# A two-layer GATv2 kernel: sixteen nodes in a row per partition in the node pass, index work woven into it, the backward walk over z written out

## Chip, cores and metric

The kernel runs on one core of one Trainium2 chip. The metric is the device time of one execution in microseconds (us), taken as the median of several runs. TensorE is called PE below, VectorE DVE, ScalarE ACT, GpSimd POOL and SyncE SP, as in the profile.

## What is computed

100,000 nodes with 64 features each, 50,000 edges sorted by target node, 32 features per edge. The nodes are layer-normed and clipped at zero, two graph attention layers (GATv2) follow, and the input is added back. Every node also has a loop edge to itself, whose features are the mean of those of its incoming edges.

```python
def _gatv2(x, src, dst, eattr, W, b, We, att, bias, n_nodes):
    xl = x @ W + b
    m = _leaky(xl[src] + xl[dst] + eattr @ We)
    logits = m @ att
    mx = jax.ops.segment_max(logits, dst, num_segments=n_nodes)
    e = jnp.exp(logits - mx[dst])
    denom = jax.ops.segment_sum(e, dst, num_segments=n_nodes)
    alpha = e / denom[dst]
    out = jax.ops.segment_sum(xl[src] * alpha[:, None], dst, num_segments=n_nodes)
    return out + bias
...
deg = jax.ops.segment_sum(jnp.ones_like(dst, dtype=edge_attr.dtype), dst, num_segments=n)
loop_attr = jax.ops.segment_sum(edge_attr, dst, num_segments=n) / jnp.maximum(deg, 1.0)[:, None]
...
h = _gatv2(x, src_a, dst_a, ea_a, W1, b1, We1, att1, bias1, n)
action_logits = _gatv2(h, src_a, dst_a, ea_a, W2, b2, We2, att2, bias2, n)
...
h = jnp.maximum(_layernorm(x, axis=-1), 0.0)
x = x + _L0_gnn_ref(h, edge_index, edge_attr_32, ...)
```

## The kernel before

Edges lie in 128 partitions of C = 392, cut into U = 49 turns of T = 8 a partition. The program has these stages, one after another.

1. **Setup.** Indices, weights, and a count by matmul of how many edges end in which node (`marks`, `count`), from which every node gets the place of its z (`gmap`).
2. **Node pass.** 49 turns of 2,048 nodes. SP loads x (`load_dense`, L360) into one of XN = 8 slots. DVE takes the statistics of two turns at a time, called a pair here (`node_stats`, L911), and works out mean and deviation in a chain of small steps (`norm_chain`, L934 to L975). The steps of that chain are woven with those of `out_dense` (L985, adds z to x for the output) and `dst_stats` (L900, statistics of gathered rows): `weave` takes one step of each in turn. ACT normalises (L1322), PE turns and multiplies, ACT copies out (L1343, L1335). SP saves the node rows of 129 numbers into `table` (`save_nodes`, L381), gathered rows (`save_fetched`, L368) and the output rows (`save_out`, L397). All of SP's steps stand in one queue in a fixed order, so that each wait holds back all that is behind it: in step k, save_nodes(k-1), then a wait for the landing of save_out(k-4), load_dense(k+4), save_fetched(k), save_out(k-3). A turn here is two blocks of 1,024 nodes, so that a partition has eight neighbouring nodes from each block, and each stream has two transfers a turn. POOL gathers x rows of the edges' targets beside it (L538, `RING<-in_x,dsti`). In the end DVE works out nine vectors on where equal targets lie (L1001 to L1010).
3. **Edge pass of layer 1.** POOL gathers one row of `table` per edge, 128 to an instruction, 392 instructions (L538, `RING<-table,src_i`). DVE, ACT and PE work through `turn`. Between the turns U-1 and U DVE does `runs()` (L1096 to L1137): 30 small operations which make the indices and masks that the seam and the last pass use.
4. **Seam of layer 1.** The state of runs that cross partitions is put right (`seam`, `spread_tails`, `spread_heads`), and POOL patches z.
5. **Z passed back.** `turn2` walks over the turns from the last to the first: one multiply over a turn (L1251), then eight dependent steps of 64 numbers (L1256), each handing a run's z to the edge before. SP loads z and saves the result. On DVE and on SP this is a hardware loop of four turns behind five that are written out; in the loop the values waited for are in registers.
6. **Edge pass of layer 2.** POOL first fetches z for RZ = 26 turns (`fetch`, L538, `RING<-table,zi`, eight instructions a turn), then for each turn scatters eight times to `out` (`put`, L542) and fetches eight times. A put waits for DVE's `turn3` (L1275). Only the order of the queue makes the first put wait for the 208 fetches; it also needs turn 0 of `turn3`, which stands on DVE behind all of `turn2`. A second seam ends the program.

```python
            turns(dve, -2, 6, U - 2, turn, 4)
            for k in range(U - 2, U):
                turn(k, k % 4)
            runs()
            for k in range(U, U + 2):
                turn(k, k % 4)
...
            for k in range(RZ):
                fetch(k)
            for k in range(U - RZ):
                put(k)
                fetch(k + RZ)
```

## Time and profile before

| what | us |
|---|---|
| median of 3 runs (lowest, highest) | 2307.83 (2300.36, 2308.54) |
| the profiled execution's own time | 2306.04 |
| its span in the profile | 2304.3 |
| DVE / ACT / PE / POOL busy | 1425.7 / 1013.0 / 1415.4 / 1631.9 |

The profile's page has the busy time of each engine, slices of the span, the chain of waits that ended last, and groups of instructions by line of code. No engine is busy for the whole span: the stages have different limits, so the stages are read one by one, by the windows and the timeline.

### The profile page before, as it was taken

How to read it: one execution, taken by the hardware profiler on the slowest of the kernel's cores; microseconds unless marked ns; L12 is line 12 of the kernel's file. 1: busy time of each engine (PE TensorE's matmuls, PEld its weight loads, DVE VectorE, ACT ScalarE, POOL GpSimd, SP SyncE). 2: the span in 40 equal slices, each digit the busy share in tenths (PEclk: the TensorE clock that was granted, in tenths of full speed). 3: DMA queues.
4: the chain of work that ended last, by engine and by line, in shares of the span. 5: the costliest groups of instructions: out<-in, count | busy, mean ns of one | idle time of the engine just before them, and what ended most of it. 6: DMA issues, size and time to landing. Idle time of an engine off the chain costs nothing.

```text
span 2304.3 us, 38844 instructions
## 1 busy us (share of the span) xinstructions
PE 1415.4 (61%) x10009; PEld 1122.6 (49%) x10009; DVE 1425.7 (62%) x5032; ACT 1013.0 (44%) x2562; POOL 1631.9 (71%) x1606
## 2 busy tenths in 40 slices
PE   4884676666589999999930000087445445568873
PEld 2442555555455666666610000087445445568873
DVE  6888566767568888888875555455332332355664
ACT  4773998889676676766610000022111111122221
POOL 7772677777177777777707777457777777777777
PEclk9997888889799999999965555577666666677776
DMA  6110799999755666666514444323222222233331
GB/s 219 26 25 9 267 317 307 308 318 315 267 151 167 178 170 175 174 169 174 163 53 133 116 112 117 106 89 94 77 77 59 78 77 60 76 101 112 100 110 53
DMA packets 187163, 328.27 MB, mean 142 GB/s; under 512 B 42289, under 2 KB 60497, under 8 KB 186916
## 3 DMA queue, kind: packets, MB, share of 16 engines
q1 hardware_dynamic: 136214, 264.02, 33.0%
q0 software_dynamic: 50560, 62.84, 14.0%
q8 instruction: 53, 0.87, 0.2%
q14 instruction: 66, 0.54, 0.1%
q10 hardware_dynamic: 270, 0.00, 0.0%
HBM read 155.85 MB, written 180.03 MB: 146 GB/s over the span
## 4 chain that ended last, share of the span: by engine, by line
POOL 44%; issue 26%; DVE 9%; DMA 7%; PE 5%; ACT 4%; SPq 3%; POOLq 0%; DVEq 0%
POOL RING L538 26%; POOL out L542 18%; DMA out<-BIG 5%; PE pY L1547 3%; ACT BIG L1322 3%; DVE RING L835 3%; DMA BIG<-in_x 2%; DVE stats L911 2%; SPq L360 1%; DVE stats L900 1%; DVE BIG L985 1%; ACT BIG L1335 1%; POOLq L542 0%; DVEq L835 0%; SPq L368 0%
## 5 line engine op out<-in xcount | busy, mean ns | idle before, releaser
L542 POOL DMA_INDIRECT out<-BIG,sca_i x392 | 413.3, 1054 | 158.2 <-issue 119.1
L538 POOL DMA_INDIRECT RING<-in_x,dsti x392 | 401.9, 1025 | 171.6 <-issue 122.2
L538 POOL DMA_INDIRECT RING<-table,src_i x392 | 401.3, 1024 | 162.2 <-issue 119.2
L538 POOL DMA_INDIRECT RING<-table,zi x392 | 398.7, 1017 | 119.5 <-issue 119.5
L1707 PE MATMUL pW<-ident,RING 128*128 128x128 f32 x392 | 119.9, 405 | 554.1 <-issue 554.0
L1707 PEld LDWEIGHTS pW<-ident,RING 128*128 128x128 f32 x392 | 96.5, 303 | 556.5 <-issue 556.3
L1370 ACT ACTIVATE BIG<-pW,zb 128x512 f32<-128x512 f32 x98 | 67.3, 687 | 622.8 <-PE pW L1709 597.4
L1322 ACT ACTIVATE BIG<-BIG,nmr,rstd 128x64 f32<-128x64 f32 x784 | 265.1, 432 | 60.4 <-DVE nmd L975 60.4
L1493 PE MATMUL pT<-ident,BIG 128*64 128x128 f32 x1568 | 126.5, 312 | 131.7 <-ACT BIG L1322 131.7
L1280 DVE TENSOR_TENSOR BIG<-BIG 128x512 f32<-128x512 f32 x49 | 33.9, 692 | 274.7 <-DMA out<-BIG,sca_i 273.9
L1513 PEld LDWEIGHTS pL<-attr,BIG 128*128 128x128 f32 x1568 | 179.0, 192 | 0.0
L1493 PEld LDWEIGHTS pT<-ident,BIG 128*64 128x64 f32 x1568 | 99.0, 155 | 163.2 <-ACT BIG L1322 140.4
L1513 PE MATMUL pL<-attr,BIG 128*128 128x2 f32 x1568 | 178.0, 249 | 0.0
L911 DVE BATCH_NORM_STATS2 stats<-BIG 128x6 f32<-128x64 f32 x784 | 101.6, 208 | 114.2 <-DMA BIG<-in_x 114.1
L1256 DVE SCALAR_TENSOR_TENSOR BIG<-BIG,notlast 128x64 f32<-128x64 f32 x391 | 111.7, 286 | 85.6 <-DVE BIG L1256 73.5
L1547 PE MATMUL pY<-RING 128*128 128x392 bf16 x784 | 141.7, 335 | 21.1 <-DVE RING L835 21.1
L835 DVE TENSOR_SCALAR RING<-rcnt,den_all 128x784 bf16<-128x784 f16 x392 | 139.2, 424 | 21.8 <-PE pY L1547 21.8
L1304 ACT ACTIVATE RING<-rcnt,m_all 128x128 bf16<-128x128 f16 x392 | 125.1, 390 | 54.8 <-PE pY L1547 34.0
L1357 ACT ACTIVATE EX<-DX 128x32 f32<-128x32 f32 x98 | 22.0, 225 | 273.9 <-DVE DX L681 273.9
L1408 ACT ACTIVATE BIG<-BIG,nmd,rsd 128x64 f32<-128x64 f32 x392 | 134.6, 428 | 0.0
L706 DVE TENSOR_TENSOR_SCAN ST<-RM,V 128x512 f32<-128x512 f32 x98 | 119.5, 1220 | 1.8
L694 DVE TENSOR_TENSOR V<-RING,EX 128x512 f32<-128x512 f32 x98 | 107.1, 1093 | 14.7 <-ACT EX L1357 14.5
(327 smaller groups left out, 3485.7 us busy)
## 6 DMA issues: line engine op xcount, KB each, us to landing
table<-BIG SPq DMA_DIRECT2D x97, 516.0 KB
BIG<-xd_all SPq DMA_DIRECT2D x98, 256.0 KB, 3.2
st_all<-ST SPq DMA_DIRECT2D x98, 256.0 KB
BIG<-in_x SPq DMA_DIRECT2D x97, 256.0 KB
out<-BIG SPq DMA_DIRECT2D x97, 256.0 KB
xd_all<-RING SPq DMA_DIRECT2D x49, 256.0 KB, 4.7
el_all<-EL SPq DMA_DIRECT2D x49, 256.0 KB
table<-BIG SPq DMA_DIRECT2D x49, 256.0 KB
```

What stands on the lines that cost most here:

```text
L538: pool.indirect_dma_start(out=to, out_offset=None, in_=rows_of, in_offset=bass.IndirectOffsetOnAxis(ap=index, axis=0)).then_inc(signal, 16)
L542: pool.indirect_dma_start(out=rows_of, out_offset=bass.IndirectOffsetOnAxis(ap=index, axis=0), in_=frm, in_offset=None, bounds_check=limit ...
L706: dve.tensor_tensor_scan(acc.rearrange("p f t -> p (f t)"), RM[:, 0:D, :].rearrange("p f t -> p (f t)"), V[:, 0:D, :].rearrange("p f t -> ...
L835: last = dve.tensor_scalar(OH[:, q, c, 0:2 * LO], iota_lo, lo_f[:, bass.ds(g * CG + c, 1)], None, ALU.is_equal)
L911: last = dve.bn_stats(stats[:, q, (2 + 2 * i) * T + t, :], XD[:, k % XN, t, :])
L1304: last = act.activation(OH[:, q, c, 2 * LO:OHW], iota_lo[:, 0:P], ACT.Sign, bias=hi_f[:, bass.ds(g * CG + c, 1)])
L1322: last = act.activation(TD[:, r, b, t, 0:D], XD[:, k % XN, b * T + t, :], ACT.Relu, bias=nmr[:, j % 2, c], scale=rstd[:, j % 2, c])
L1408: last = act.activation(H[:, r, t, :], XR[:, r, t, :], ACT.Relu, bias=nmd[:, c], scale=rsd[:, c])
L1493: last = pe.matmul(to[t % 2 * D:(t % 2 + 1) * D, t // 2 * P:(t // 2 + 1) * P], tile_[:, t, :], ident[:, :], start=True, stop=True)
L1513: last = pe.matmul(pL[:, c:c + 2], mz[:, 2 * i + h, j * P:(j + 1) * P], attr[:, layer, h, :], start=(h == 0), stop=(h == 1))
L1547: last = pe.matmul(pY[:, h, 0:LO], OH[:, q, c, 2 * LO:OHW], OH[:, q, c, h * LO:(h + 1) * LO], start=(isinstance(g, int) and g + c == 0), s ...
L1707: pe.matmul(pM[:, c], zs[:, c], ident[:, :], start=True, stop=False)
```

## The change

**Blocks.** A block is now 2,048 nodes, a partition's sixteen nodes are neighbours, and each of load_dense, save_nodes and save_out is one transfer a turn, of 4,096 or 8,256 bytes a partition. The counting matmuls are cut at 400 and 384 columns of the same 784, and the memsets of `firsts` stand behind the count.

```diff
-    DB = P * T
-    NDB = -(-N // DB)
-    TAILP = (N - (NDB - 1) * DB) // T
+    T2 = 2 * T
+    DB = P * T2
+    TAILP = (N - (U - 1) * DB) // T2
...
             def load_dense(k):
-                q = k // 2 % (XN // 2)
-                n0 = k * (2 * DB)
-                for b in range(2):
...
+                n0 = k * DB
+                p = P if k < U - 1 else TAILP
+                sp.dma_start(XD[0:p, k % XN, :, :], x[n0:n0 + p * T2, :].rearrange("(p t) d -> p t d", p=p)
+                             ).then_inc(s[f"dense_in{k // 2 % (XN // 2)}"], 16)
...
+                sp.dma_start(nodes[n0:n0 + p * T2, :].rearrange("(p t) d -> p t d", p=p),
+                             TD[0:p, r, :, :, :].rearrange("p b t d -> p (b t) d")).then_inc(s[f"nodes_saved{r}"], 16)
...
+                sp.dma_start(out[n0:n0 + p * T2, :].rearrange("(p t) d -> p t d", p=p), XD[0:p, k % XN, :, :]
+                             ).then_inc(s[f"out_dense_saved{r}"], 16)
...
-            link(dve, "setup", dve.memset(firsts, 1.0))
-            link(dve, "setup", dve.memset(firsts.rearrange("p (b t) -> p b t", t=T)[:, :, 0:1], 0.0))
...
+            link(dve, "setup", dve.memset(firsts, 1.0))
+            link(dve, "setup", dve.memset(firsts.rearrange("p (b t) -> p b t", t=T2)[:, :, 0:1], 0.0))
```

**Index work.** The nine operations at the end of the node pass and the 30 of `runs()` are one generator with a yield ahead of each, and three steps of it join the weave of each pair from the fourth on. `link` makes DVE wait for the operation itself before it goes on.

```diff
+            def runs_of_equal_dst():
+
+                dve.wait_ge(s["pool_filled"], 17)
+                yield
+                link(dve, "setup", dve.tensor_tensor(same[:, 0:C], dext[:, 1:C + 1], dext[:, 0:C], ALU.is_equal))
+                yield
...
+            runs = runs_of_equal_dst()
             weave(dst_stats(0))
             for j in range(J):
                 node_stats(j)
                 chains = [norm_chain(j)]
                 if j + 1 < J:
                     chains += [dst_stats(j + 1)]
+                if j >= 3:
+                    chains += [islice(runs, 3)]
                 weave(chain(*(out_dense(k) for k in range(max(0, 2 * j - 4), 2 * j - 2))), *chains)
...
+            weave(runs)
...
             turns(dve, -2, 6, U - 2, turn, 4)
-            for k in range(U - 2, U):
-                turn(k, k % 4)
-            runs()
-            for k in range(U, U + 2):
+            for k in range(U - 2, U + 2):
                 turn(k, k % 4)
```

**Seam.** The six operations on the heads of runs leave `spread_tails` and stand behind the request for ACT's exponentials.

```diff
                 dve.sem_inc(s["tails_ready"], 1)
+
+            def head_sums(layer):
...
                 dve.sem_inc(s["row_exps_asked"], 1)
+                head_sums(layer)
```

**Z passed back.** DVE's side is written out; SP's side keeps its loop.

```diff
-            turns(dve, 0, 5, U, turn2, 4)
+            for k in range(U):
+                turn2(k, k % 4)
```

How the order of instructions moves, at three places. First, DVE in the node pass, one pair's statistics and the start of the weave behind them (`BIG<-BIG` is out_dense, `lnb` the chain that ends in what ACT waits for, `stats<-RING` dst_stats). Before:

```order
L911 BN_STATS stats<-BIG 128x6 x32
L985 TENSOR_TENSOR BIG<-BIG 128x512
L934 TENSOR_TENSOR lnb<-stats 128x48
L935 TENSOR_TENSOR lnb<-stats 128x48
L936 TENSOR_TENSOR lnb<-stats 128x48
L900 BN_STATS stats<-RING 128x6
L985 TENSOR_TENSOR BIG<-BIG 128x512
L939 SCALAR_TENSOR_TENSOR lnb<-lnb 128x48
```

The same place with the change, in the pair that takes the reciprocal:

```order
L898 BN_STATS stats<-BIG 128x6 x32
L972 TENSOR_TENSOR BIG<-BIG 128x512
L921 TENSOR_TENSOR lnb<-stats 128x48
L922 TENSOR_TENSOR lnb<-stats 128x48
L923 TENSOR_TENSOR lnb<-stats 128x48
L887 BN_STATS stats<-RING 128x6
L999 RECIPROCAL rcnt<-cnt 128x392
L972 TENSOR_TENSOR BIG<-BIG 128x512
L926 SCALAR_TENSOR_TENSOR lnb<-lnb 128x48
```

An index operation now stands ahead of the next step of the chain, in each of the first three rounds of a pair's weave. Second, DVE at the end of edge pass 1. Before, between the last addition L1059 of one turn and the multiply L694 of the next (the other 23 rows of runs() are left out between these two pieces):

```order
L1059 TENSOR_TENSOR BIG<-BIG 128x512
L1096 TENSOR_SCALAR lastm<-notlast 128x392
L1097 TENSOR_SCALAR tmpd<-eq,sm 128x392
L1098 TENSOR_SCALAR tmpc<-same 128x392
L1099 TENSOR_SCALAR tmpd<-tmpd 128x392
```

```order
L1134 TENSOR_TENSOR sm<-sm 128x1
L1136 TENSOR_SCALAR sm<-sm 128x1
L1137 TENSOR_SCALAR sm<-sm 128x1
L694 TENSOR_TENSOR V<-RING,EX 128x8x64
L695 SCALAR_TENSOR_TENSOR den_all<-EX,den_all 128x8
```

With the change:

```order
L705 TENSOR_TENSOR BIG<-pY,fin 128x512
L1133 TENSOR_TENSOR BIG<-BIG 128x512
L678 TENSOR_TENSOR V<-RING,EX 128x8x64
L679 SCALAR_TENSOR_TENSOR den_all<-EX,den_all 128x8
L683 SCALAR_TENSOR_TENSOR V<-ST,EX,V 128x64
```

The multiply follows at once. Third, DVE in the loop of turn2 (an ISA row is a wait or a semaphore's increment, L279 the one that goes with a wait on a register). Before:

```order
L1251 TENSOR_TENSOR BIG<-BIG,lastm 128x512
L279 ISA
L1256 ISA
L1256 SCALAR_TENSOR_TENSOR BIG<-BIG,notlast 128x64
L279 REGISTER_ALU
L1256 ISA
L1256 SCALAR_TENSOR_TENSOR BIG<-BIG,notlast 128x64
L279 REGISTER_ALU
```

With the change, all 49 turns read as only the first five did:

```order
L1280 TENSOR_TENSOR BIG<-BIG,lastm 128x512
L1285 SCALAR_TENSOR_TENSOR BIG<-BIG,notlast 128x64 x8
L1280 TENSOR_TENSOR BIG<-BIG,lastm 128x512
L1285 SCALAR_TENSOR_TENSOR BIG<-BIG,notlast 128x64 x8
L1280 TENSOR_TENSOR BIG<-BIG,lastm 128x512
```

The register work and the increments between the dependent steps are gone.

## Rows read from the trace of the kernel before

**Rows 1.** Windows by stage: us, busy time of each engine (instructions), PEclk, DMA share, GB/s
```profile
240.00:600.00 360.00, 244.80 (x2188) 201.26 (x2190) 240.10 (x1580) 322.83 (x879) 266.24 (x255) 0.86 0.91 308
626.00:1147.00 521.00, 472.33 (x3095) 315.51 (x3096) 425.31 (x1159) 352.66 (x869) 401.11 (x392) 0.99 0.61 171
1147.00:1210.00 63.00, 21.50 (x117) 13.45 (x115) 44.83 (x140) 8.02 (x20) 6.15 (x8) 0.65 0.17 57
1210.00:1486.00 276.00, 2.73 (x9) 1.61 (x9) 145.99 (x441) 0.89 (x3) 199.95 (x208) 0.50 0.44 115
1512.00:2304.00 792.00, 478.11 (x3408) 474.56 (x3407) 356.11 (x995) 158.38 (x287) 613.85 (x578) 0.70 0.29 85
```

**Rows 2.** Page, group of POOL's z fetches: count, busy, mean ns, idle before
```profile
L538 POOL DMA_INDIRECT RING<-table,zi x392 | 398.7, 1017 | 119.5 <-issue 119.5
```

**Rows 3.** Timeline of POOL around the first put: start us, us, engine, line, operation
```profile
1472.10 0.94 POOL L538 DMA_INDIRECT RING<-table,zi  x1 [0.30 <-issue]
1512.17 1.01 POOL L542 DMA_INDIRECT out<-BIG,sca_i  x1 [39.14 <-DVE BIG L1280]
```

**Rows 4.** Timeline of DVE, z passed back: two written-out turns, two looped ones, turn3(0)'s end
```profile
1222.28 0.76 DVE L1251 TENSOR_TENSOR BIG<-BIG,lastm 128x512 f32<-128x512 f32 x1 [0.22 <-DVE BIG L1256]
...
1225.83 0.69 DVE L1251 TENSOR_TENSOR BIG<-BIG,lastm 128x512 f32<-128x512 f32 x1 [0.22 <-DVE BIG L1256]
...
1475.45 0.69 DVE L1251 TENSOR_TENSOR BIG<-BIG,lastm 128x512 f32<-128x512 f32 x1 [0.84 <-DVE BIG L1256]
...
1481.15 0.69 DVE L1251 TENSOR_TENSOR BIG<-BIG,lastm 128x512 f32<-128x512 f32 x1 [0.83 <-DVE BIG L1256]
...
1485.75 0.28 DVE L1256 SCALAR_TENSOR_TENSOR BIG<-BIG,notlast 128x64 f32<-128x64 f32 x1 [0.22 <-DVE BIG L1256]
...
1510.64 0.69 DVE L1280 TENSOR_TENSOR BIG<-BIG 128x512 f32<-128x512 f32 x1
```

**Rows 5.** Page, DMA issues: count, KB each, median us from issue to landing
```profile
zd_all<-BIG SPq DMA_DIRECT2D x49, 256.0 KB, 2.1
```

**Rows 6.** Timeline of DVE, runs(): first and last of 30 operations, next multiply
```profile
1161.15 0.36 DVE L1096 TENSOR_SCALAR lastm<-notlast 128x392 f32<-128x392 f32 x1
...
1170.78 0.15 DVE L1137 TENSOR_SCALAR sm<-sm 128x1 f32<-128x1 f32 x1
1171.16 1.07 DVE L694 TENSOR_TENSOR V<-RING,EX 128x512 f32<-128x512 f32 x1 [0.23 <-DVE sm L1137]
```

**Rows 7.** Timeline of the seam: head sums, PE's turned tails, what follows
```profile
1183.84 0.57 DVE L1155 TENSOR_TENSOR tmpc<-hend,m_all 128x392 f32<-128x392 f32 x1 [0.15 <-DVE sm L1152]
...
1184.39 0.42 PE L1677 MATMUL pT<-ident,TS 128*98 128x128 f32 x1
...
1187.42 0.55 DVE L1176 COPY row<-pW 1x384 f32<-1x384 f32 x1
...
1192.10 0.29 DVE L1190 COPY QT<-pW 98x128 f32<-98x128 f32 x1 [0.27 <-PE pW L1683]
```

**Rows 8.** Timeline of DVE: first of the nine operations, what follows them
```profile
604.74 0.57 DVE L1001 TENSOR_TENSOR same<-dext 128x392 f32<-128x392 f32 x1
...
611.06 1.29 DVE L985 TENSOR_TENSOR BIG<-BIG 128x512 f32<-128x512 f32 x2
```

**Rows 9.** Waits, 240 to 600 us: who waited for whom, us, times, longest
```profile
SPq L381 <- ACT BIG L1335: 137.3, 40, 6.2
...
DVE stats L911 <- DMA BIG<-in_x: 114.1, 20, 11.0
...
ACT BIG L1322 <- DVE nmd L975: 28.8, 17, 3.6
```

**Rows 10.** DMA queue, 445:446.5 (table rows), 425:426.5 (2,048-byte rows), 22:36 (50,000-byte): packets, MB, share
```profile
q1 hardware_dynamic: 166, 0.62, 101.3%
...
q1 hardware_dynamic: 326, 0.60, 103.2%
...
q1 hardware_dynamic: 93, 4.65, 101.0%
```

More of the change, by code:

```diff
@@ L1 @@
 from contextlib import ExitStack
-from itertools import chain
+from itertools import chain, islice
 import concourse.bass as bass
@@ L204, in gnn_kernel @@
         OH0 = 18 * F
-        OHW = 2 * LO + P
+        OHW = L + P
         OHN = 2 * CG * OHW // 2
         OH = RING[:, OH0:OH0 + OHN].bitcast(BF16).rearrange("p (s c w) -> p s c w", s=2, c=CG)
-        cum, has, gmap = (RING[:, OH0 + i * 2 * LO:OH0 + (i + 1) * 2 * LO] for i in range(3))
+        cum, has, gmap = (RING[:, OH0 + i * L:OH0 + (i + 1) * L] for i in range(3))
         gmap = gmap.bitcast(I32)
-        assert max(OHN, 3 * 2 * LO) <= (RZ - 18) * F
+        assert max(OHN, 3 * L) <= (RZ - 18) * F
         BIG = sb("BIG", [P, 2 * XN * F + TN * 2 * T * R])
@@ L448, in _ @@
             for r in range(2):
[L449 removed]
+                wait(sp, s[f"out_dense_saved{r}"], 16 * uses_of(r, 2), s["sp_went_on"])
             wait(sp, s["ea_padded"], 32, s["sp_went_on"])
@@ L866, in _ @@
             dve.wait_ge(s["edges_counted"], C // CG)
-            link(dve, "setup", dve.tensor_copy(has.rearrange("p (h l) -> p h l", h=2), pY[:, :, 0:LO]), s["setup_made"], 1)
+            for h, c in enumerate(HALVES):
+                link(dve, "setup", dve.tensor_copy(has[:, c], pY[:, h, 0:c.stop - c.start]))
+            dve.sem_inc(s["setup_made"], 1)
             dve.wait_ge(s["setup_multiplied"], 3)
-            for h in range(2):
-                link(dve, "setup", dve.tensor_tensor_scan(cum[:, h * LO:(h + 1) * LO], firsts, pY[:, h, 0:LO], 0.0,
-                                                          ALU.mult, ALU.add))
@@ L875, in _ @@
+            link(dve, "setup", dve.tensor_copy(tot[:, 0, :], cum3[:, :, T2 - 1]), s["setup_made"], 1)
+            for h, c in enumerate(HALVES):
+                link(dve, "setup", dve.tensor_scalar(has[:, c], pY[:, h, 0:c.stop - c.start], 0.0, None, ALU.is_gt))
+            dve.sem_inc(s["setup_made"], 1)
             dve.wait_ge(s["setup_multiplied"], 4)
-            link(dve, "setup", dve.tensor_copy(tot[:, 1, :], pZ[:, P:P + NDB]))
-            link(dve, "setup", dve.tensor_tensor_scan(tot[:, 2, :], ones[:, 0:1].to_broadcast([P, NDB]), tot[:, 1, :],
+            link(dve, "setup", dve.tensor_copy(tot[:, 1, :], pZ[:, P:P + U]))
@@ L1303, in marks @@
                 for c in range(CG):
-                    last = act.activation(OH[:, q, c, 2 * LO:OHW], iota_lo[:, 0:P], ACT.Sign,
+                    last = act.activation(OH[:, q, c, L:OHW], iota_lo[:, 0:P], ACT.Sign,
                                           bias=hi_f[:, bass.ds(g * CG + c, 1)])
@@ L1545, in count @@
                 for c in range(CG):
-                    for h in range(2):
-                        last = pe.matmul(pY[:, h, 0:LO], OH[:, q, c, 2 * LO:OHW], OH[:, q, c, h * LO:(h + 1) * LO],
+                    for h, half in enumerate(HALVES):
+                        last = pe.matmul(pY[:, h, 0:half.stop - half.start], OH[:, q, c, L:OHW], OH[:, q, c, half],
                                          start=(isinstance(g, int) and g + c == 0), stop=True, skip_group_check=True)
@@ L1556, in _ @@
             pe.wait_ge(s["setup_made"], SIGNED_COUNTS)
-            for h in range(2):
-                last = pe.matmul(pY[:, h, 0:LO], apart[:, :], has[:, h * LO:(h + 1) * LO], start=True, stop=True)
+            for h, half in enumerate(HALVES):
+                last = pe.matmul(pY[:, h, 0:half.stop - half.start], apart[:, :], has[:, half], start=True, stop=True)
             last.then_inc(s["setup_multiplied"], 1)
             pe.wait_ge(s["setup_made"], BLOCK_SUMS)
-            pe.matmul(pZ[:, 0:NDB], above[:, :], tot[:, 0, :], start=True, stop=True)
-            pe.matmul(pZ[:, P:P + NDB], ones[:, :], tot[:, 0, :], start=True, stop=True).then_inc(s["setup_multiplied"], 1)
+            pe.matmul(pZ[:, 0:U], above[:, :], tot[:, 0, :], start=True, stop=True)
+            pe.matmul(pZ[:, P:P + U], ones[:, :], tot[:, 0, :], start=True, stop=True).then_inc(s["setup_multiplied"], 1)
             pe.wait_ge(s["setup_made"], COUNTS_READ)
```

224 lines of the change are left out of this document (118 added, 106 removed).

## The prediction

> **What bounds the kernel now.** I read the chain of waits first: over 40% of it is POOL, so the question is where POOL is held up. The windows by stage [rows 1] answer it. In edge pass 1 (626 to 1147 us) POOL has all its 392 gathers back to back; its end hangs on when the node pass ends. Then POOL is nearly idle for 63 us (1147 to 1210), 8 instructions, while DVE finishes the pass and does the seam. From 1210 to 1472 POOL fetches 208 times, each costing its mean of 1.017 us and 0.30 us of issue [rows 2]. Then it stands still for 39.14 us, waiting for DVE [rows 3], and from 1512 to the end it has its remaining fetches and puts without another wait on DVE. So end = end of node pass + gathers + seam + 208 fetches + the 39.14 us + the rest, and an edit counts only if it shortens the node pass, the seam or that one wait.
>
> In the node pass (240 to 600 us, 879 ACT instructions at 20 a turn, so 44 turns of 8.2 us) the DMA engines are busy 0.91 of the time and ACT 322.8 of 360 us [rows 1]. Neither is full: DVE waits 114.1 us for loads, ACT 28.8 us for DVE, SP 137.3 us for ACT [rows 9]. It is a ring of waits: load, statistics, norm chain, ACT, save_nodes on SP, next load; a load that is issued behind one pair's output feeds the pair after the next.
>
> **Z passed back: -39.1 us.** A written-out turn takes 1225.83 - 1222.28 = 3.55 us, a looped one 1481.15 - 1475.45 = 5.70 [rows 4]. 44 turns are looped, so DVE should be done 44 x 2.15 = 95 us earlier, near 1391 in place of 1486. Turn 0 of turn3 ended at 1510.64 + 0.69, which is 25.3 us behind the last step of turn2 at 1485.75 + 0.28 [rows 4], so it would now end near 1417. POOL has its 208 fetches done at 1473 either way [rows 3]. What is late next is POOL itself; the gain is capped by its wait, 39.14 us, and the other 56 us buy nothing. The pace need not even be 3.55: turn2 may end as late as 1473 - 25.3 = 1447.7, which is (1447.7 - 1212) / 49 = 4.8 us a turn (the fourth turn began at 1222.28 [rows 4], so the first near 1212). SP keeps its loop; its save of a turn lands 2.1 us after issue [rows 5] and DVE needs that slot one turn later, 3.55 us: it fits, with little over. Ends: 0 (rival below) and -39.1; I take -39.1, since five turns did run at 3.55 with the same transfers. Against it stands a dearer fetch: the 208 here cost 199.95 / 208 = 0.96 us each [rows 1], the other 184, which run beside turn3, (398.7 - 199.95) / 184 = 1.08 [rows 2]. Turn3's first 25 us now fall beside some 20 fetches: +2.4 us, ends 0 and +25 (all 208).
>
> **runs(), at the end of edge pass 1: -10.0 us.** POOL is idle, and DVE is the chain. From 1161.15 to the multiply at 1171.16 lie 10.01 us [rows 6]. The multiply's inputs (gathered rows, exponentials of that turn) were there before. What would be late next is the last turn's logits from PE, which DVE needs some 3 us into the next turn, and which had the same 10 us to spare. Ends -9 and -10; I take -10.0.
>
> **Head sums, moved within the seam: +0.4 us.** Six operations take 1187.42 - 1183.84 = 3.6 us while PE turns the tails, which PE has done by about 1184.8 [rows 7]. Moved, DVE waits up to 0.7 us there, and the sums fill the later gap of 0.27 us [rows 7], which they overfill. DVE has the same work in both orders. Ends -0.3 and +0.7. The second seam lies beside POOL's last puts: 578 instructions with their issue, 613.9 + 578 x 0.30 = 787, fill the last 792 us [rows 1].
>
> **Index work in the node pass: +8.2 us.** The nine operations took 611.06 - 604.74 = 6.3 us [rows 8] at a place where nobody waited (the last saves needed only ACT), so nothing is gained there. Together with the 10.0 us of runs() 16.3 us go into the weaves of 15 pairs, each ahead of the norm chain's next step, so ACT gets its numbers later by as much. A delay in one pair holds back the loads of the pair after the next, two interleaved rings share the cost, and I take half, 8.2 us. Ends: 0, if the slack of ACT's queue takes it, and 16.3.
>
> **One transfer in place of two: -10.6 us.** From the shares of windows with one size of packet [rows 10]: 0.62 MB in 1.013 x 1.5 us x 16 engines is 25.5 bytes per ns, 162 ns for a table row of 4,128 bytes; 0.60 MB in 1.032 x 1.5 x 16 is 24.2, 84.6 ns for 2,048 bytes. Two of these take 169 ns, so a packet costs some 8 ns beside its bytes. Three streams lose 49 x 128 packets each, 18,800 / 16 x 8 ns = 9.4 us, and 147 transfers' completion packets at as much are 1.2 us. With the engines busy 0.91 of the time [rows 1] I count it in full. Ends: 0, if the ring of waits does not feel it, and -37 (second rival). The shorter issue on SP is in that end.
>
> **Setup: +0.4 us.** Two memsets now stand in DVE's chain behind the count; a 392-wide operation is 0.36 us [rows 6], so at most +0.7, at least 0.
>
> Sum: -39.1 + 2.4 - 10.0 + 0.4 + 8.2 - 10.6 + 0.4 = **-48.3 us**. Against the profiled execution's own time, 2306.0, that is 2257.7. The median shown is 1.8 us above that execution, so I forecast **2259 us**.
>
> **The rivals.**
> - *The node pass gains more.* If each removed transfer shortens the ring (issue on SP, gap between two halves), ACT becomes the limit. What can be won is ACT's idle time, 360 - 322.8 = 37 us in 360 [rows 1], against my net -2.4 there. With the woven work still paid in part: about -27 beyond the forecast, **2232**. For it: SP's loads wait in the same queue as four long issues. Against: the engines have only 0.09 of 360 us, 32 us, free before they are full.
> - A rule that would make it far more is in the Trainium skill, DMA: Bandwidth & Descriptors, section on the anatomy of one DMA: some 2 us fixed for each transfer and the bytes at 436 GB/s. As an estimate by that page, seven transfers and 2.3 MB a turn make 19 us, four make 13, so 49 turns would give -290 us. The trace does not bear it out as a sum: the turn with seven transfers takes 8.2 us [rows 1], since they overlap.
> - *The index work is paid in full and the transfers give nothing*, because the norm chain is what each ring waits for. +8.1 and +10.6: **2278**.
> - *Writing out gives nothing.* SP's loop still waits on registers and may set the pace of turn2, or saves may land too late for the slot; from 4.8 us a turn on the gain shrinks, at 5.6 it is gone. +39: **2298**. Against it: the five written-out turns had the same transfers and ran at 3.55 us.
> - *Slower: long packets are dear.* The one stream of 50,000-byte packets ran at 4.65 MB in 1.01 x 14 us, 329 GB/s, against 387 for 2,048 bytes [rows 10]. If 4,096 and 8,256 bytes ran so, 102.8 MB of node traffic would take 102.8e3 x (1/329 - 1/387) = 47 us longer in a stage whose engines are 0.91 busy. -48.3 + 10.6 + 47 = +9, **2317**; from 335 GB/s down the kernel is slower than before. Against: 4,128 bytes ran faster per byte than 2,048, and the 50,000-byte packets went from DRAM to DRAM.
>
> **How the numbers follow.** Forecast 0.64, larger gain 0.14, index work in full 0.12, writing out without effect 0.05, long packets 0.03, and 0.02 for what I do not see. About 0.5% (11.5 us) can be told from no change: faster means below 2296. The first three are faster (0.90), of the fourth a little over half (partial gain), so 0.93; 0.04 for no change; 0.03 for slower. The range takes in most of the second case and the third's mean: 2234 to 2277; beyond it lie under 0.2.
>
> **What would show it.** Right: POOL's first put follows its last fetch without a wait on DVE, and turn2 takes near 3.6 us a turn with no waits on landings; the time from POOL's last gather of edge pass 1 to its first fetch falls by 10 us (63 to about 53); POOL's first gather from table starts up to 10 us earlier than 626; the queue's packets fall by 18,800. Wrong: a first table gather after 635 (the woven work is dear), or before 605 (the ring was held by the transfers), a share of the queue's time that has not fallen though packets have, or a new wait of POOL on DVE behind the 208 fetches.

## The result and the profile after

The changed kernel takes **2288.55 us** (median of 8 runs, 2286.71 to 2293.68) against 2308.14 us before (8 runs), a ratio of 0.9922, 95% interval [0.9906, 0.9937]: 20 us less, not the 49 forecast, and 11.6 us above the top of the range. A second series of the same two kernels gave 0.991 [0.9881, 0.994]. The profiled execution has a span of 2291.9 us, 12.4 less than the span of before.

**Where the passes begin and end.** Two groups of instructions on POOL: count, busy time and mean, idle time ahead and what ended it:

```profile
L522 POOL DMA_INDIRECT RING<-table,src_i x392 | 409.2, 1044 | 196.0 <-issue 118.5 <-DMA table<-BIG 74.7 <-DVE den_all L679 2.0
L522 POOL DMA_INDIRECT RING<-table,zi x392 | 409.7, 1045 | 119.5 <-issue 119.5
```

The same by tile RING: shortest, median and longest instruction in ns, then start of the first and of the last in us:

```profile
L522 POOL DMA_INDIRECT RING<-in_x,dsti x392: 938/944/1934, 12.9 to 574.1; - x196
L522 POOL DMA_INDIRECT RING<-table,src_i x392: 940/947/1793, 651.0 to 1180.4; - x196
L522 POOL DMA_INDIRECT RING<-table,zi x392: 940/974/1702, 1234.7 to 1998.8; - x196
```

In the kernel before the last two stand at 626.7 to 1146.3 (gathers from table) and 1209.8 to 2008.3 (fetches of z). I call **node pass** the time from POOL's return to the x gathers behind the setup to its first gather from table. It returns at 208.3 us in the kernel before, and here at 211.5:

```profile
211.54 0.94 POOL L522 DMA_INDIRECT RING<-in_x,dsti  x1 [30.81 <-DVE stats L887]
```

The difference of the spans then falls apart like this:

| stretch | before | after | difference | forecast |
|---|---|---|---|---|
| setup | 208.3 | 211.5 | +3.2 | +0.4 |
| node pass | 418.4 | 439.5 | **+21.1** | -2.4 |
| gathers of edge pass 1 | 519.6 | 529.4 | **+9.8** | 0 |
| last gather to first z fetch | 63.5 | 54.3 | -9.2 | -9.6 |
| first z fetch to the end | 1094.5 | 1057.2 | -37.3 | -36.7 |
| sum | | | -12.4 | -48.3 |

Three rows of five came as predicted (the setup ends between 207.8 and 211.5 us in all kernels here, so its 3 us are no effect of the change). Two didn't, and they are 33 of the 36 us.

**Z passed back.** POOL around the first put, where [rows 3] had a wait of 39.14 us:

```profile
1508.12 0.95 POOL L522 DMA_INDIRECT RING<-table,zi  x1 [0.30 <-issue]
1509.37 1.01 POOL L526 DMA_INDIRECT out<-BIG,sca_i  x1 [0.30 <-issue]
```

DVE in turn2, written out, against [rows 4]:

```profile
1246.87 0.69 DVE L1280 TENSOR_TENSOR BIG<-BIG,lastm 128x512 f32<-128x512 f32 x1 [0.22 <-DVE BIG L1285]
1247.59 2.53 DVE L1285 SCALAR_TENSOR_TENSOR BIG<-BIG,notlast 128x64 f32<-128x64 f32 x8
1250.34 0.69 DVE L1280 TENSOR_TENSOR BIG<-BIG,lastm 128x512 f32<-128x512 f32 x1 [0.22 <-DVE BIG L1285]
```

1250.34 - 1246.87 = 3.47 us a turn, and the put follows the last fetch at the price of an issue. The gathers of z themselves became dearer by more than forecast, and the puts (`out<-BIG`) cheaper; first before, then after:

```profile
L542 POOL DMA_INDIRECT out<-BIG,sca_i x392 | 413.3, 1054 | 158.2 <-issue 119.1 <-DVE BIG L1280 39.1
L526 POOL DMA_INDIRECT out<-BIG,sca_i x392 | 403.9, 1030 | 119.4 <-issue 119.4
```

The 392 fetches took 409.7 us in place of 398.7 [rows 2], the 392 puts 403.9 in place of 413.3.

**The end of the node pass.** Timeline of SP's queue and of POOL, start and duration; x3 is a group of three issues with the waits between them:

```profile
626.69 0.33 SPq L371 DMA_DIRECT2D table<-BIG  x1
627.12 0.38 SPq L363 DMA_DIRECT2D xd_all<-RING  x1
627.60 0.86 SPq L381 DMA_DIRECT2D out<-BIG  x1
630.87 0.26 SPq L371 DMA_DIRECT2D table<-BIG  x1
631.22 20.76 SPq L381 DMA_DIRECT2D out<-BIG  x3
651.01 0.94 POOL L522 DMA_INDIRECT RING<-table,src_i  x1 [74.72 <-DMA table<-BIG]
```

The last table transfer is issued at 630.87, and POOL, which waits for nothing else, starts at 651.01: 20.1 us. In the kernel before it was 4.7 (622.05 to 626.71):

```profile
621.67 0.33 SPq L381 DMA_DIRECT2D table<-BIG  x1
622.05 0.42 SPq L378 DMA_DIRECT2D table<-BIG  x1
622.57 5.23 SPq L397 DMA_DIRECT2D out<-BIG  x5
626.71 0.94 POOL L538 DMA_INDIRECT RING<-table,src_i  x1 [43.02 <-DMA table<-BIG]
```

And the windows of after, in which the last two columns are the DMA share and GB/s:

```profile
627.00:636.00 9.00, 2.48 (x18) 2.06 (x18) 2.28 (x4) 1.75 (x4) 0.00 (x0) 0.84 0.84 326
636.00:651.00 15.00, 0.00 (x0) 0.00 (x0) 0.00 (x0) 0.00 (x0) 0.00 (x0) 0.50 0.12 52
240.00:600.00 360.00, 239.06 (x2152) 196.34 (x2150) 248.83 (x1578) 317.23 (x863) 257.48 (x257) 0.86 0.88 302
```

For 15 us every engine of the core is idle, and the DMA engines are busy 0.12 of the time: two of sixteen, at 26 bytes per ns each, about the 24.2 to 25.5 that one engine moved in [rows 10]. The transfer is not short of bandwidth but of engines. The last block has (100,000 - 48 x 2,048) / 16 = **106 partitions**, and 106 = 2 x 53. Its 106 x 8,256 = 875 KB take 16.8 us on two engines. Before, the last transfer had 84 partitions. The Trainium skill has the rule (DMA: Bandwidth & Descriptors, section on why a DMA increments its semaphore by 16): a transfer is spread over the largest number of engines up to 16 that divides the outermost dimension of its source and of its target. By it 106 gives 2 and 84 gives 14; the share of 0.12 agrees.

In the middle of the node pass (third row) the engines move 302 GB/s at 0.88, against 308 at 0.91 [rows 1], though the queue's packets fell from 136,214 to 115,076, by what I had counted with the completion packets:

```profile
q1 hardware_dynamic: 115076, 264.01, 33.0%
q0 software_dynamic: 50560, 62.84, 12.6%
```

q1's share of the time, 33.0%, is what it was. So packets fell and time did not, which the prediction had put down as a sign that it was wrong.

### The profile page after: what moved, and what is told of

It is laid out like the page before. It is cut to its first block, busy times and chain, and to the rows that moved or that the text cites. A ratio compares the mean times of both kernels' runs of the same rounds, so it can differ in the third digit from the quotient of the medians.

```text
span 2291.9 us, 37324 instructions
## 1 busy us (share of the span) xinstructions
PE 1413.6 (62%) x10009; PEld 1121.6 (49%) x10009; DVE 1427.3 (62%) x5034; ACT 1012.6 (44%) x2562; POOL 1632.3 (71%) x1606
## 3 DMA queue, kind: packets, MB, share of 16 engines
q1 hardware_dynamic: 115076, 264.01, 33.0%
## 4 chain that ended last, share of the span: by engine, by line
POOL 51%; issue 17%; DMA 11%; DVE 7%; PE 5%; ACT 4%; SPq 2%; DVEq 1%; POOLq 0%; ACTq 0%
POOL RING L522 34%; POOL out L526 17%; DMA out<-BIG 9%; PE pY L1577 3%; ACT BIG L1352 3%; DVE RING L817 2%; DMA BIG<-in_x 1%; DVE stats L898 1%; SPq L363 1%; SPq L355 1%; DVE stats L887 0%; POOLq L526 0%; DMA table<-BIG 0%; ACT BIG L1438 0%; ACT BIG L1365 0%
## 5 line engine op out<-in xcount | busy, mean ns | idle before, releaser
L522 POOL DMA_INDIRECT RING<-table,src_i x392 | 409.2, 1044 | 196.0 <-issue 118.5
L522 POOL DMA_INDIRECT RING<-in_x,dsti x392 | 393.3, 1003 | 173.2 <-issue 120.5
L522 POOL DMA_INDIRECT RING<-table,zi x392 | 409.7, 1045 | 119.5 <-issue 119.5
L526 POOL DMA_INDIRECT out<-BIG,sca_i x392 | 403.9, 1030 | 119.4 <-issue 119.4
L1577 PE MATMUL pY<-RING 128*128 128x400 bf16 (+1 forms) x784 | 141.1, 334 | 23.2 <-DVE RING L817 23.2
```

The lines of the kernel that those rows point to most:

```text
L522: pool.indirect_dma_start(out=to, out_offset=None, in_=rows_of, in_offset=bass.IndirectOffsetOnAxis(ap=index, axis=0)).then_inc(signal, 16)
L526: pool.indirect_dma_start(out=rows_of, out_offset=bass.IndirectOffsetOnAxis(ap=index, axis=0), in_=frm, in_offset=None, bounds_check=limit ...
L1577: last = pe.matmul(pY[:, h, 0:half.stop - half.start], OH[:, q, c, L:OHW], OH[:, q, c, half], start=(isinstance(g, int) and g + c == 0), s ...
```

## The experiments

Ratios are to the kernel before, run beside them on the same chip. Node pass and gathers of edge pass 1 come from one profile of each, as in the table above. In two profiles of the same code (b_woven) they differ by 4 and 10 us, so a smaller difference between two single profiles does not show an effect by itself.

| kernel | median, us | ratio [95%] | node pass | gathers |
|---|---|---|---|---|
| after, second series | 2286.55 | 0.9910 [0.9881, 0.9940] | 438.3 | 526.0 |
| tail_nodes | 2277.62 | 0.9866 [0.9844, 0.9887] | 429.7 | 526.5 |
| tail_nodes_out | 2271.39 | 0.9837 [0.9823, 0.9852] | 426.8 | 521.0 |
| tail_all | 2269.93 | 0.9827 [0.9810, 0.9843] | 422.1 | 521.2 |
| tail_load_out | 2281.82 | 0.9885 [0.9856, 0.9915] | 439.2 | 518.9 |
| z_only | 2275.19 | 0.9844 [0.9824, 0.9864] | 419.9 | 521.8 |
| unwoven | 2263.64 | 0.9813 [0.9794, 0.9831] | 417.4 | 520.8 |
| halves_t | 2278.73 | 0.9867 [0.9844, 0.9889] | 428.7 | 530.3 |
| halves_p | 2300.92 | 0.9975 [0.9959, 0.9990] | 458.7 | 521.6 |
| b_idx | 2264.91 | 0.9803 [0.9790, 0.9817] | 418.5 | 521.8 |
| b_one | 2266.26 | 0.9816 [0.9802, 0.9829] | 420.8 | 522.4 |
| b_woven | 2274.07 | 0.9844 [0.9831, 0.9858] | 426.6 | 529.2 |
| b_woven, second series | 2267.08 | 0.9837 [0.9806, 0.9867] | 422.6 | 519.6 |

### The last block cut at 96 partitions

Four kernels cut the last block's transfers of one or more streams into 96 and 10 partitions, and leave all else as changed:

```diff
+            def pieces(k, cuts):
+                ends = (0, *cuts, TAILP) if k == U - 1 else (0, P)
+                return list(zip(ends[:-1], ends[1:]))
...
-                sp.dma_start(nodes[n0:n0 + p * T2, :].rearrange("(p t) d -> p t d", p=p),
-                             TD[0:p, r, :, :, :].rearrange("p b t d -> p (b t) d")).then_inc(s[f"nodes_saved{r}"], 16)
+                for a, z in pieces(k, NODE_CUTS):
+                    sp.dma_start(nodes[n0 + a * T2:n0 + z * T2, :].rearrange("(p t) d -> p t d", p=z - a),
+                                 TD[a:z, r, :, :, :].rearrange("p b t d -> p (b t) d")).then_inc(s[f"nodes_saved{r}"], 16)
```

> The changed kernel, with only the table transfer of the last block (106 partitions) cut into one of 96 and one of 10 partitions. Theory (the transfer of 106 partitions runs on 2 of the 16 DMA engines, since 106 is 2 x 53): it lands some 5 us after issue in place of 20.1, the first gather from table starts near 636 instead of 651, the time falls by 15 us to about 2273; the save of the output tail stays slow, so SP's first load of the edge pass still comes 12 to 13 us behind the first gather. Rival (the 20 us are the backlog of three streams of long packets at the end of the pass, to which every transfer of the tail adds): landing still 15 to 20 us, time 2284 to 2289.

> The changed kernel, with the table transfer and the output transfer of the last block both cut into 96 and 10 partitions. Theory: 15 us from the table tail, and 9 more because SP's first load of the edge pass comes 4 us behind the first gather in place of 12.8, so that POOL no longer waits for free slots: 2264, and the gathers of edge pass 1 take 520 us in place of 529. Rival (edge pass 1 is longer for another reason, as the place of the rows in table): 2273, gathers still near 529.

> The changed kernel, with load, table and output transfer of the last block all cut into 96 and 10 partitions. Theory: beside the 24 us of the two saves, up to 5 us of DVE's wait for the last load: 2259 to 2264, the time that was forecast. Rival (what is lost in the node pass comes from the woven index work and the large transfers all along): no more than 5 us from the tail in all, 2283 or more.

> The changed kernel with load and output transfer of the last block cut at 96 partitions, and the table transfer left at 106. Theory: the table transfer still lands 17 to 20 us after issue, on two engines; the load's 5 us are won (node pass about 434), and the output tail is behind the table tail on its two engines only, so SP's first load comes 5 to 8 us behind the first gather: 2281. Rival (the load on two engines costs nothing): node pass 439.

With the table transfer cut, POOL starts 6.5 us after its issue (630.99 to 637.5), and the node pass is 9.8 us shorter; the time falls by 13 us in the ratios (0.9922 to 0.9866), against 15 expected. With the output cut too, SP's first load of the edge pass comes 4.1 us behind POOL's first gather (639.16 - 635.1) instead of 12.8 (663.85 - 651.0), and the gathers take 521.0 us, as expected, though the time of 2271.39 lies nearer to the rival's 2273 than to my 2264. With all three, the node pass is 422.1 and the time 2269.93, 6 us above what I expected. The table transfer is what carries it: cut only load and output, and it lands after 20.2 us (627.52 to 647.7), the node pass stays at 439.2. There the rival held: the load on two engines costs nothing that can be seen, and my 2281 was met (2281.82) for another reason, as SP's first load came 4.1 us behind the first gather and not 5 to 8. All profiles bear that out. From POOL's return to the issue of the last table transfer there pass 415.6 to 423.2 us in five kernels with the last load uncut (after, after_again, tail_nodes, tail_nodes_out, cut53 below), and 415.9 and 419.0 in the two with it cut (tail_all, tail_load_out). So of the 17.4 us between after and tail_all 13.9 are the landing (20.1 to 6.2), and the other 3.5 an earlier issue, which moves as much between executions. The rivals of tail_nodes and tail_all, a backlog or a loss all along the pass, fell. The end of tail_all, for comparison with the fence above:

```profile
624.81 0.74 SPq L376 DMA_DIRECT2D table<-BIG  x2
625.65 6.44 SPq L386 DMA_DIRECT2D out<-BIG  x3
631.04 0.95 POOL L527 DMA_INDIRECT RING<-table,src_i  x1 [56.25 <-DMA table<-BIG]
```

The same cause, made worse; the first line is that of tail_all:

```diff
-    LOAD_CUTS, NODE_CUTS, OUT_CUTS = (96,), (96,), (96,)
+    LOAD_CUTS, NODE_CUTS, OUT_CUTS = (), (53,), ()
```

> The changed kernel, with only the table transfer of the last block cut, into 53 and 53 partitions. Theory (a transfer is spread over the largest number of engines up to 16 that divides its partitions): 53 is prime, so each half runs on one engine, and if both take the same one the first gather from table comes some 35 to 40 us after the issue of these transfers in place of 20, with the DMA share at 0.06 in between; the time rises by 15 to 20 us. Rival (the tail is slow because of its bytes or of a backlog): two transfers land as one did, 15 to 20 us, DMA share 0.12 or more.

It was timed once (2300.38 us, 12 above the changed kernel where 15 to 20 were expected). Two transfers of 53 partitions, timeline and windows of its end:

```profile
626.18 0.77 SPq L376 DMA_DIRECT2D table<-BIG  x2
627.06 36.21 SPq L386 DMA_DIRECT2D out<-BIG  x3
662.30 0.94 POOL L527 DMA_INDIRECT RING<-table,src_i  x1 [87.82 <-DMA table<-BIG]
```

```profile
649.00:661.00 12.00, 0.00 (x0) 0.00 (x0) 0.00 (x0) 0.00 (x0) 0.00 (x0) 0.50 0.06 27
```

36.1 us, at a share of 0.06: one engine of sixteen, the same for both halves. The same bytes in the same place took 6 us, 20 us or 36 us by the divisors of their partitions alone.

### One part of the change alone

z_only is the kernel before with turn2 written out on DVE, and nothing else.

> The kernel before, with only DVE's side of turn2 written out. Theory: POOL's wait of 39.1 us ahead of the first put is gone, the fetches beside turn3 are a little dearer: 37 us less, 2271 (ratio 0.984). Rival (the gain of 37 us in that stage needs the other edits too, or the extra code costs elsewhere): 2280 to 2308.

The stretch from the first z fetch on is 1059.4 us in place of 1094.5: -35.1, ratio 0.9844, as the theory has it. This one edit gives about 35 us; the whole change gave 20.

### The weave and the index work

unwoven is tail_all with the 39 index operations in a row behind the last out_dense. b_idx and b_woven have the old blocks and two transfers a stream, with the other edits of the change; b_woven keeps the weave, b_idx has the operations in a row.

```diff
-                if j >= 3:
-                    chains += [islice(runs, 3)]
                 weave(chain(*(out_dense(k) for k in range(max(0, 2 * j - 4), 2 * j - 2))), *chains)
-            weave(runs)
-
             for k in range(2 * J - 4, U):
                 weave(out_dense(k))
+            weave(runs)
```

> The kernel with the last block cut in all three streams, and the 39 index operations taken out of the weave and put in one row behind the last out_dense. Theory (the prediction's: half of the woven work is paid in the node pass): from POOL's first gather of x to its first gather of table 8 us less than the 422.1 us measured with them woven, the time 8 us lower, since DVE is idle for some 15 us behind the last out_dense in any case; should the first turn of the edge pass wait for them, up to 3 us come back. Rival 1 (the slack takes them whole): no change, 420 to 424 us. Rival 2 (they are paid in full or more): 16 us less.

> The changed kernel without the new blocks and without the weave: blocks of 1,024 nodes and two transfers a stream and turn as before, turn2 written out, head sums moved, the 39 index operations in a row behind the last out_dense. Theory (by now: larger blocks and fewer packets give next to nothing in the node pass, since its engines move some 312 GB/s in either form): node pass (first gather of x to first gather of table) 418 to 420 us against 417.4 with the new blocks, time 2264 to 2268, ratio 0.982. Rival (the prediction's: 18,800 packets fewer are worth 10.6 us, and the new blocks with a mended tail keep that): node pass 428, time 2274.

> As the kernel of old blocks with the index work in a row, but with three of the 39 operations woven into each pair from the fourth on, as in the change. Theory (the weave costs what it cost with the new blocks, 4.7 us of the 16.3): node pass 4 to 6 us longer than that kernel's. Rival 1 (half, as predicted): 8 us. Rival 2 (with two transfers a stream the ring has slack and hides it): 0 to 2 us.

In the new blocks the weave costs 422.1 - 417.4 = 4.7 us of node pass and 3 us of time (0.9827 to 0.9813). In the old blocks it costs 8.1 and 4.1 us in two profiles, and in the ratios 8 to 9 us (0.9803 against 0.9837 and 0.9844), in part by the long gathers of one b_woven profile, told of below. More profiles can be laid side by side up to the issue of the last table transfer, since its landing is what the cuts change: in the new blocks it comes 410.9 and 412.0 us after POOL's return with the work in a row (unwoven, heads_back), and 415.6 to 423.2, 418.8 in the mean, in the seven with the weave. So the weave costs some 7 us, near the half that I took (8.2), and not the whole 16.3. In a row behind the last out_dense the work costs nothing that can be seen: the gathers of edge pass 1 take 520.8 and 521.8 us.

unwoven and b_idx differ in the blocks alone (and, ahead of the node pass, in the setup that goes with them), and their node passes are 417.4 and 418.5 us: **the new blocks are worth 1.1 us**, not 10.6. Other profiles without the weave say the same: 418.1 for heads_back, 418.4 and 419.9 for before and z_only, whose node pass is the same code. With the weave, tail_all is 0.5 and 4.5 us shorter than b_woven, which is no more than the scatter. The DMA queue in the window from 300 to 540 us, packets, MB and share, first of the kernel before:

```profile
q1 hardware_dynamic: 29235, 68.68, 78.8%
```

then of unwoven:

```profile
q1 hardware_dynamic: 16759, 68.88, 78.6%
```

Both move 29 turns in these 240 us. 12,476 packets fewer, at 8 ns each on 16 engines, are 6.2 us or 2.6% of the engines' time, yet the share is the same. The packet records of the trace show why, in ns, of the same window:

```
bytes   before: most common, mean    unwoven: most common, mean
2,048              84,   90                    84,   84
4,128             160,  178                     -
4,096               -                         159,  183
8,256               -                         312,  356
```

The most common durations are what I had worked out: two packets of 2,048 take 168, one of 4,096 takes 159, so 9 ns are saved (8 for table rows). But the means of the long packets lie 14 to 15% above them (356 against 312), those of the short ones 7 to 11%: two short ones take 181 and 356 ns in the mean, about what one long one does (183 and 356). What a packet saves when undisturbed is lost again in the mean. Why is open.

### The number of transfers and their shape

halves_t is tail_all with two transfers a stream, each with eight of a partition's sixteen nodes (packets as before the change); halves_p has two transfers of 64 partitions each (long packets); b_one is b_idx with one transfer over both old blocks (as many packets, half the transfers).

```diff
-                return list(zip(ends[:-1], ends[1:]))
+                return [(a, z, slice(h * T, (h + 1) * T)) for a, z in zip(ends[:-1], ends[1:]) for h in range(2)]
```

```diff
-                ends = (0, *cuts, TAILP) if k == U - 1 else (0, P)
+                ends = (0, *cuts, TAILP) if k == U - 1 else (0, P // 2, P)
```

```diff
+                    sp.dma_start(XD[:, k % XN, :, :].rearrange("p (b t) d -> p b (t d)", b=2), both(x[n0:n0 + 2 * DB, :])
+                                 ).then_inc(sem_, 16)
```

> The kernel with the last block cut in all three streams, but each stream again in two transfers a turn, each with eight of a partition's sixteen nodes, so that packets are of 2,048 and 4,128 bytes as before the change. Theory (a packet costs some 8 ns beside its bytes): the node pass 10 us longer than 422.1, packets up by 18,800. Rival (the larger transfers give nothing, since the ring of waits does not feel them, or their later landing takes back what fewer packets give): within 3 us of 422.1, or shorter by up to 10.

> As the kernel with the last block cut, but each stream in two transfers a turn of 64 partitions each, so that packets stay at 4,096 and 8,256 bytes. It tells the length of packets from the number of transfers. Theory (it is the packets): within 2 us of 422.1 for the node pass, packets about as in the changed kernel. Rival (it is the issue on SP and the fixed part of a transfer): longer by as much as the kernel with halves of nodes, 5 to 10 us.

> As the kernel of old blocks with the index work in a row, but each stream in one transfer a turn over both blocks of 1,024 nodes, so that packets keep their number and size and only the number of transfers is halved. Theory (the number of transfers does not matter): node pass within 2 us. Rival (a transfer's fixed part is felt by the ring): 5 to 10 us shorter; or longer, should the half that lands first no longer be of use to anyone.

b_one: 420.8 us against 418.5, ratios 0.9816 and 0.9803. Half the transfers with the same packets give nothing, which bears out what the prediction said against the rule of a fixed part for each transfer: they overlap. halves_t: 6.6 us longer than tail_all, between the theory at 10 and the rival at 3; but the old blocks with the same packets and the same weave had 422.6 and 426.6, so most of this may be the interleaved addresses or the execution. That stays open. (Its time, 9 us above tail_all in the ratios, has the long gathers of edge pass 1 in it, of which below.) halves_p refuted my expectation, which had it at +2 or +5 to +10: it is **36.6 us longer**. Its window from 300 to 540:

```profile
q1 hardware_dynamic: 16242, 61.63, 82.8%
```

61.63 MB took 82.8% where tail_all, with packets of the same length and the same weave, moved 67.53 in 78.0%: 19.4 against 22.5 bytes per ns and engine. It is not the number of transfers: halves_t has as many and moved 66.40 MB in 76.2%, 22.7. What is left is the partitions that a transfer covers. The Trainium skill (SBUF — State Buffer, section on issuing two DMAs to hit both halves) says that only one transfer over all 128 partitions reaches all 16 ports of SBUF, and that two at once on the two halves are little better than one of them. The direction agrees, at a loss of 14% here; that it is the ports was not shown by a run.

### The head sums

heads_back is unwoven with the six sums back in spread_tails.

```diff
                 dve.sem_inc(s["row_exps_asked"], 1)
-                head_sums(layer)
```

> The kernel of new blocks with mended tail and the index work in a row, with the six head sums back in spread_tails. Theory: from POOL's last gather of edge pass 1 to its first fetch of z 53.8 us in place of 54.2, as the move was costed at +0.4. Rival: no difference, or longer by up to 3.6, if the sums now hold back the chain of the seam.

It was timed once (2262.27 us): from the last gather to the first z fetch 53.6 us, against 54.2 in unwoven, b_idx and tail_all. The move costs +0.6; forecast +0.4.

### Edge pass 1: the kernel or the execution

> The changed kernel once more, unaltered. The question is what its edge pass 1 owes to the kernel and what to the execution: the gathers took 529.4 us in its first profile, 521 in that of the kernel with mended tail; of the 9, 5 came with SP's late first load, and the other 3 to 4 with a gather of up to 2 us in nearly every turn from the 235th us of the pass on. Theory (the late load belongs to the kernel, the long gathers to the phase between POOL and DVE in one execution): node pass 438 to 440 again, gathers 526 to 530. Rival (all of it belongs to the kernel): 529 again.

> The kernel of old blocks with the index work woven in once more, unaltered. In its first profile the gathers of edge pass 1 took 529.2 us against 521.8 with the index work in a row, though nothing of the pass differs; one gather a turn lasted 1.4 to 1.6 us beside three wide DVE operations. Theory (phase of the execution): a profile with 521 to 523, or one of either kind, and the median of the runs between; node pass 426 to 427 again. Rival (it follows from the kernel): 529 again.

The 9.8 us have two shares. The first belongs to the kernel: with SP's first load 12.8 us behind the first gather (659.65 - 646.8 in this profile), DVE starts late and POOL fills its slots. POOL of after_again, some 45 us into the pass:

```profile
686.02 0.94 POOL L522 DMA_INDIRECT RING<-table,src_i  x1 [0.30 <-issue]
691.91 0.94 POOL L522 DMA_INDIRECT RING<-table,src_i  x1 [4.94 <-DVE den_all L679]
```

That is 4.6 us more than an issue. In the profile shown of after the same wait is shorter:

```profile
693.87 0.94 POOL L522 DMA_INDIRECT RING<-table,src_i  x1 [2.00 <-DVE den_all L679]
```

The four profiles with the late first load have gathers of 526.0 to 529.4 us; all others but two (b_woven and halves_t, of which below) have 518.9 to 522.4. So the late load costs some 5 us, in one profile as that wait, in three as a wait of 2.0 us and longer gathers. The second share belongs to the execution: b_woven took 529.2 us in one profile and 519.6 in the next, with the same code. In the long one 31 gathers start over 1.6 us behind the one before them, most of them one to a turn, against 10 in the short one. One of them, in the middle here (b_woven, timeline of POOL and DVE):

```profile
1006.73 0.94 POOL L538 DMA_INDIRECT RING<-table,src_i  x1 [0.30 <-issue]
1007.73 1.07 DVE L719 TENSOR_TENSOR BIG<-ST,fin 128x512 f32<-128x512 f32 x1
1007.98 1.59 POOL L538 DMA_INDIRECT RING<-table,src_i  x1 [0.30 <-issue]
1008.72 0.68 DVE L721 TENSOR_TENSOR BIG<-pY,fin 128x512 f32<-128x512 f32 x1
1009.43 0.69 DVE L1147 TENSOR_TENSOR BIG<-BIG 128x512 f32<-128x512 f32 x1
```

It starts 0.25 us behind the wide multiply L719 and lasts 1.59 us. In the second profile the gather near it starts 0.77 us behind L719 and lasts 1.08:

```profile
1007.47 1.07 DVE L719 TENSOR_TENSOR BIG<-ST,fin 128x512 f32<-128x512 f32 x1
1008.24 1.08 POOL L538 DMA_INDIRECT RING<-table,src_i  x1 [0.30 <-issue]
1008.46 0.69 DVE L721 TENSOR_TENSOR BIG<-pY,fin 128x512 f32<-128x512 f32 x1
```

All traces show the same relation. In each of the 17 profiles 43 to 45 gathers of the pass start while this multiply (L703 to L719, by kernel) runs. Those that found over 0.25 us of it left lasted as long as was left plus 0.77 us, to within 0.01; the only exceptions are three that began within 0.03 us of it and were not held. So a gather waits for the end of DVE's instruction. With over 0.5 us left there started 28 of 44 in the long profile of b_woven and 9 of 45 in the short one; over 0.94 us each, these gathers took 17.3 and 9.5 us in all, which is 8 of the 9.7 us by which POOL's busy time differs. In halves_t it was 31, in after 22, and in the other 13 profiles 6 to 14, so those two are of the long kind too. The operations that hold a gather (beside L719 also L694, L706, L1118 and L1147 in b_woven) have all their inputs in SBUF. Beside one with an input in PSUM a gather is not held, as here in b_woven, with 0.43 us of L1160 left:

```profile
1001.09 0.75 DVE L1160 SCALAR_TENSOR_TENSOR BIG<-pW,zb,BIG 128x512 f32<-128x512 f32 x1 [0.50 <-ACT BIG L1424]
1001.41 0.94 POOL L538 DMA_INDIRECT RING<-table,src_i  x1 [0.31 <-issue]
```

In this profile 62 gathers started beside such operations, with 0.44 us left in the mean, and none lasted over 0.95. The Trainium skill (SBUF — State Buffer, section on its two separate sides) says that VectorE, in an operation with both inputs in SBUF, and GpSimd, in one that reads SBUF, share a pair of ports, and that the one which comes second waits for the whole instruction of the other. The trace agrees, by the durations above.

The pass repeats every eight gathers, so the phase in which it starts can last; as an estimate from these rows, half a us in each of 49 turns would be up to 24 us, and 8 to 10 were seen. What sets the phase is open. The profile shown of after fell into the long kind from the 235th us of the pass on, and it is also 5 us above the median of its runs (2293.68 against 2288.55).

## Why the prediction was wrong

- **Z passed back, -39.1 + 2.4**: the wait was right: a turn at 3.47 us, the 39.14 us gone and the surplus of DVE worth nothing. -37.3 after, -35.1 alone. The rival of SP's loop setting the pace is refuted. That +2.4 fits is in part luck: the fetches became dearer by 11.0 us, within the ends I gave, and the puts, which I had not priced, cheaper by 9.4; in z_only it was 10.2 and 6.7.
- **runs(), -10.0, and head sums, +0.4**: right. -9.2 together, with the sums at +0.6.
- **Index work in the weave, +8.2**: right in mechanism and about in size: 4.7 us in the new blocks, some 7 by the issue of the last table transfer over nine profiles, 4.1 and 8.1 in the old. The rival with 16.3 is refuted. It is spread over 14 pairs, not 15 (the generator has 40 steps, three to a pair). What I failed to weigh is that the weave bought nothing: in a row behind the last out_dense the same work is free.
- **One transfer in place of two, -10.6**: this is the step that failed, twice over. It counted 128 partitions in each transfer and let one price per packet stand for all, and so did not look at the last block, whose count the change moves from 84 to 106. That block's table transfer ran on two engines and its landing is what POOL waits for: 17.4 us of node pass (439.5 to 422.1), 13.9 of them the landing alone, and some 5 of edge pass 1, 19 to 22 us in the ratios (0.9922 and 0.9910 to 0.9827). The forecast had no term for it. And the -10.6 themselves were 1.1: the 8 ns a packet were right for the most common duration, but the sum assumed that time saved in an engine goes to the pass. I had named 0 as an end of this term, for a ring of waits that does not feel it, and chose the other because the engines were 0.91 busy. A share of 0.91 says that packets were in flight, not that their number sets the pace.
- **The balance.** -48.3 with +17.4 for the last block, +9.5 for packets that give nothing, -3.5 for a cheaper weave, +5 to +9.8 for edge pass 1 is -20 to -15. The ratios' 18 to 21 us and the spans' 12.4, with 3.2 of setup and the long gathers in them, agree with it. The 1.1, 3.5 and 5 in it are each from single profiles, which scatter by as much.
- **The signs I had named.** A first gather from table after 635 was to mean that the woven work is dear. It came at 651.0, and the meaning was wrong: the timeline of the last 20 us, with its windows, would have told at once. The sign of a share that has not fallen though packets have came true, and it meant what I had said. The rival of dear long packets (2317) is not what happened: 8,256 bytes ran at 26.5 bytes per ns in the most common duration and 23.2 in the mean, the same as two short ones. (In that rival the kernel would turn slower from 339 GB/s down, not 335.)

The best kernels here are unwoven (0.9813 [0.9794, 0.9831]) and b_idx (0.9803 [0.9790, 0.9817]), 43 to 45 us below the kernel before and some 25 below the change. They can't be told apart, and b_one (0.9816) neither. b_idx needs none of the new blocks: turn2 written out, and the index work where DVE is idle.

## What to carry to other kernels

When a change alters the size of a block, work out the remainder and its divisors first: here a last transfer on two engines cost far more than all the others won, and it stood at a stage's end, where nothing hid it. Cut it so that the large piece has a multiple of 16 partitions (96 of 106 here). Before pricing a saving on a busy resource, ask for a run or row in which less of it did make the stage shorter; and before weaving work into a tight loop, look for a place where its engine is idle anyway. Before reading a difference of a few us between two profiles, take a second profile of each.

## What the runs showed of the hardware

- The same 875 KB from 106 partitions to DRAM landed after 6.2 us (96 + 10 partitions), 20.1 (106) and 36.1 (53 + 53), at DMA shares of 0.12 and 0.06 in the latter two.
- Two transfers of 64 partitions in place of one of 128, with packets of the same length: 19.4 against 22.5 bytes per ns and engine, and a node pass of 458.7 us against 422.1. Two transfers of 128 partitions with half the packet length: 22.7.
- Half as many transfers with the same packets: no gain (420.8 against 418.5). 12,476 packets fewer at the same bytes: no gain (78.6% against 78.8% of the engines' time).
- A gather of 0.94 us on POOL that starts with over 0.25 us left of DVE's wide multiply, whose inputs are both in SBUF, lasts until 0.77 us past the multiply's end (up to 1.79 us in all, in after). Beside one with an input in PSUM it stays at 0.94. Whether it meets the former in every turn is a matter of phase: 529.2 and 519.6 us for the same 392 gathers of the same code.
